# A two-step graph network on one core: earlier splits, later loads of groups 2 and 3, and the last message add ahead of a split

## The chip, the cores and the metric

The kernel runs on 1 core of one Trainium2 chip. The metric is device time in microseconds (us), the median over runs. Smaller is better.

## The reference, cut to what matters

The graph has 3125 nodes of 128 features and 53125 edges with 32 features each, sorted by destination. The layer is a residual block: layer norm and a ReLU, then two message steps, then a bias and the input added back.

```python
h = jnp.maximum(_layernorm(x, axis=-1), 0.0)
for _ in range(2):
    edge_input = concatenate([h[ei], h[ej], edge_attr], axis=-1)        # 128 + 128 + 32
    m_ij = relu(edge_input @ We1 + be1) @ We2 + be2
    h = h + segment_sum(m_ij, ej, num_segments=3125)
return x + h + bias
```

## The kernel before

The product with `We1` is taken per node and not per edge: there are two tables in device memory for each step, P (node rows times the part of `We1` for the source) and Q (times the part for the destination). An edge's hidden row is its source's P row, plus its destination's Q row, plus its own 32 features times the last part of `We1`. Nodes lie in 25 tiles of 128. For the first step they are made in 7 batches (`BATCHES`): six of 4 tiles (256 KB of a table) and one of 1 tile (64 KB).

The edges lie in 104 groups of 512, and one iteration takes U = 4 groups, so a step has 26 iterations. For every group:

- SyncE (`load_group`, L246) loads the source indices, the destination row broadcast to 64 partitions, and the edge features; then (`load_window`, L263) 64 rows of Q, into `rhs`. It waits once for all Q stores ahead of the first window of a step.
- GpSimd (`windowed_group`, L345) gathers P rows with indirect DMAs, one for each 128 edges: 4 for groups 0 and 2 of an iteration, 3 for groups 1 and 3.
- The fourth 128 edges of groups 1 and 3 get their P rows by TensorE instead (`fetch_rows`, L625): 25 matmuls of a one-hot matrix of the source (`src_onehot`, which VectorE builds at L892) with `p_parts`. These are the P rows as three bf16 parts that sum to the fp32 row. ScalarE makes the first part; `split` on VectorE (L867) makes the other two with three operations. VectorE joins the result (L899).
- ScalarE (`build_picks`) makes the one-hot matrix of the destination; TensorE (`pre_activation`, L622) multiplies it with the window of Q; VectorE adds the gathered rows (`add_gathered`, L922); ScalarE takes the ReLU; TensorE sums the messages of a group into its window of nodes (`sum_messages`, L652 and L655); VectorE adds that to `msgT` and, in the first step, the degrees to `deg_one` (`add_messages`, L934 and L936).

From the fourth iteration on, each iteration also finishes one tile of nodes of the next table (23 `LOOP_TILES`); the last two tiles (the tail) are done once the step's last message is added: TensorE multiplies them (L683, L684) for P and then Q, VectorE adds the old tables (L951), ScalarE's queue stores them. The next step's gathers wait for that P store.

Semaphores order the engines, and each engine runs its own program in the order written. Three places matter here.

1. The opening of VectorE's windowed branch. After its flag is read it waits for `ids_placed` (ScalarE has put the window numbers, with which one-hots are compared, into PSUM, L435), for `q_prod` (all Q batches are multiplied), and for three older things. It then splits batches 0 to 3 (`split_first`, L1066), builds the source one-hot of group 0 and enters `windowed_iteration` (L976). Batches 4, 5 and 6 are split inside it, after groups 0 and 1 (`SPLIT_AT`). On TensorE the first half of the fetch (12 tiles) needs 3 batches split, the second half (13 tiles) needs all 7 (`PARTS_FOR`). Its order there is: `pre_activation` of group 0, first half, `pre_activation` of group 1, second half.
2. SyncE's queue. It stores P batches 0 to 4, then loads groups 2 and 3 (six DMAs), then stores the 7 Q batches, each when ScalarE has staged it, and then loads the windows. ScalarE's own queue stores P batches 5 and 6.
3. The end of the first step on VectorE: three last message adds, with the split of tile 22 ahead of the last, then the source one-hot of the next step, then the two tail adds.

Of the kernel before, what the change touches and what calls it, by code (L numbers as in the profile page):

```python
# [8 lines left out]
STEPS = 2  # L9
# [20 lines left out]
BATCHES = [(b, min(BATCH, NODE_TILES - b)) for b in range(0, NODE_TILES, BATCH)]  # L30
# [9 lines left out]
LOOP_TILES = ITERS - LAG  # L40
# [5 lines left out]
def gnn_kernel(nc, x, src_groups, dst_groups, dst_row, src_row, group_base, edge_t, we1, be1, we2, be2, bias,  # L46
# [11 lines left out]
    with ctx:  # L58
# [3 lines left out]
        def sem(name):  # L62
            return ctx.enter_context(nc.semaphore(name))
# [87 lines left out]
        q_prod = sem("q_prod")  # L151
# [22 lines left out]
        ids_placed = sem("ids_placed")  # L174
# [39 lines left out]
        def dve_share(n):  # L214

            return n - NORM_BY_POOL if n == BATCH else n
# [12 lines left out]
        def _(sp):  # L229
# [16 lines left out]
            def load_group(s, i, u, first):  # L246
                k = i * U + u
                done = s * GROUPS + k
                if not first:
                    sp.wait_ge(gathered[u], 16 * rows_before(s, i, u))  # L250
                sp.dma_start(src_idx[:, u, :], src_groups[:, bass.ds(k, 1), :].rearrange("p g j -> p (g j)")  # L251
                             ).then_inc(idx_in[u], 16)
                if not first:
                    sp.wait_ge(dst_far_ready, done - U + 1)
                sp.dma_start(dst_rows[:, u, :],
                             dst_row[0:1, bass.ds(k * EDGE_GROUP, EDGE_GROUP)].to_broadcast([WINDOW, EDGE_GROUP])
                             ).then_inc(dstrow_in[u], 16)
                if not first:
                    sp.wait_ge(pre_done, done - U + 1)
                sp.dma_start(lhs[WINDOW:WINDOW + CE, u, :], edge_t[:, bass.ds(k * EDGE_GROUP, EDGE_GROUP)]  # L260
                             ).then_inc(window_in[u], 16)
# [21 lines left out]
                sp.wait_ge(p_staged, b + 1)  # L283
                sp.dma_start(p_v[0][:, t0:t0 + n, :], base_tab[:, t0:t0 + n, 0, :]).then_inc(p_stored[0], 16)
            for b, (t0, n) in enumerate(BATCHES):
                if b == 0:
                    for u in range(2, U):
                        load_group(0, 0, u, True)
                sp.wait_ge(q_staged, b + 1)
                sp.dma_start(q_v[0][:, t0:t0 + n, :], base_tab[:, t0:t0 + n, 1, :]).then_inc(q_stored[0], 16)  # L290
# [509 lines left out]
        def _(dve):  # L800
# [77 lines left out]
            def split_tiles(s, t, n=1):  # L878

                dve.wait_ge(first_parts, len(BATCHES) + t + 1)  # L880
                dve.wait_ge(parts_ready, len(BATCHES) + t)
                split(p_parts[s + 1][:, bass.ds(t, n), :, :], (tile_out if n == 1 else tail_out)[:, 0:n, 0, :],
                      len(BATCHES) + t)

            def build_src_onehot(s, i, u):

                if u == 0:
                    dve.wait_ge(src_spread, s * ITERS + i + 1)
                if not (isinstance(i, int) and s == 0 and i == 0):
                    dve.wait_ge(rows_fetched, U * (s * ITERS + i) + u - U + 1)  # L890
                t0, t1 = FETCH[u]
                nc.vector.tensor_tensor(src_onehots[u // SPREAD][:, t0:t1, :],  # L892
                                        src_ids[u // SPREAD].unsqueeze(1).to_broadcast([P, t1 - t0, P]),
                                        node_ids[:, t0:t1, :].bitcast(bf16), ALU.is_equal).then_inc(src_onehot_ready, 1)
# [8 lines left out]
            def build_sum_onehot(s, i, u, first):  # L903

                k = i * U + u
                if not first:
                    dve.wait_ge(msgs_summed, s * GROUPS + k - U + 1)
                nc.vector.tensor_tensor(onehot[:, u, :, :],  # L908
                                        rel[:, bass.ds(k, 1), :].rearrange("p g j -> p (g j)").unsqueeze(2)
                                        .to_broadcast([P, TILES, WINDOW]),  # L910
                                        window_ids_ps.unsqueeze(1).to_broadcast([P, TILES, WINDOW]),
                                        ALU.is_equal).then_inc(sum_onehot_built, 1)
# [63 lines left out]
            def windowed_iteration(s, i, first, tile, first_tile=False, last=False):  # L976
                opening = first and s == 0
                for u in range(U):
                    closing = last and s < STEPS - 1
                    if closing and SPREAD <= u + 1 < U:  # L980
                        if u == SPREAD:
                            dve.sem_inc(src_onehot_ready, U - SPREAD)
                    elif u < U - 1 and not (opening and u == 1) and not (first and s > 0 and u + 1 < SPREAD):
                        build_src_onehot(s, i, u + 1)
                    build_sum_onehot(s, i, u, opening)
                    if u >= 1 or not first:
                        seq = s * GROUPS + i * U + u - 1
                        it = rows_before(s, i + (u >= 1), (u - 1) % U)
                        add_gathered(s, seq, it, (u - 1) % U, opening)
                    if opening:  # L990
                        split_first(SPLIT_AT[u])
                    if opening and u == 1:
                        build_src_onehot(s, i, u + 1)
                    if u == U - 1 and not last:
                        build_src_onehot(s, i + 1, 0)
                    if u == U - 1 and tile and not first_tile and s < STEPS - 1:
                        split_tiles(s, i - LAG - 1)
                    if closing and u == PE_GROUPS[-1]:
                        dve.wait_ge(rows_fetched, U * (s * ITERS + i) + U)
                        dve.sem_inc(rows_joined, 1)  # L1000
                    elif u in PE_GROUPS:
                        join_rows(s, i, PE_GROUPS.index(u))
                    if opening and u == 3:
                        dve.wait_ge(deg_ready, 1)
                    if u >= 3 or not first:
                        k = i * U + u - 3
                        add_messages(s, window_base(k), s * GROUPS + k, (u - 3) % U, opening and u == 3)
                if tile:
                    finish_tiles(s, i - LAG, first_tile)
# [64 lines left out]

            flag = outside_flag(dve)
            with dve.If(flag == 0):
                dve.wait_ge(ids_placed, 1)
                dve.wait_ge(ids_ready, 2)
                dve.wait_ge(msg_zero, 1)
                dve.wait_ge(q_prod, len(BATCHES))  # L1080
                dve.wait_ge(pool_norm_done, sum(dve_share(n) < n for _, n in BATCHES))
                split_first(range(0, 4))
                build_src_onehot(0, 0, 0)
                for s in range(STEPS):
                    if s > 0:
                        split_tiles(s - 1, LOOP_TILES, TAIL_TILES)
                        for u in range(1, SPREAD):
                            build_src_onehot(s, 0, u)
                    windowed_iteration(s, 0, True, False)
                    with dve.Fori(1, LAG) as i:  # L1090
                        windowed_iteration(s, i, False, False)
                    windowed_iteration(s, LAG, False, True, True)
                    with dve.Fori(LAG + 1, ITERS - 1) as i:
                        windowed_iteration(s, i, False, True)
                    bases = [window_base(k) for k in range(GROUPS - 3, GROUPS)]
                    windowed_iteration(s, ITERS - 1, False, True, last=True)
                    add_gathered(s, s * GROUPS + GROUPS - 1, rows_before(s, ITERS, U - 1), U - 1, False)
                    add_messages(s, bases[0], (s + 1) * GROUPS - 3, (GROUPS - 3) % U, False)
                    add_messages(s, bases[1], (s + 1) * GROUPS - 2, (GROUPS - 2) % U, False)
                    if s < STEPS - 1:  # L1100
                        split_tiles(s, LOOP_TILES - 1)
                    else:
                        keep_tail(s)
                    add_messages(s, bases[2], (s + 1) * GROUPS - 1, (GROUPS - 1) % U, False)
                    if s < STEPS - 1:
                        build_src_onehot(s + 1, 0, 0)
                    if s < STEPS - 1:
                        finish_tiles(s, LOOP_TILES, n=TAIL_TILES)
                    else:
                        finish_tail(s)  # L1110
# [52 lines left out]
```

## Time and profile before

| | us |
|---|---|
| median of 3 runs | 966.67 |
| lowest and highest of them | 966.07, 967.14 |
| the profiled execution, its own time | 963.89 |
| its span (first to last instruction) | 962.1 |

| engine | busy us | share of the span |
|---|---|---|
| TensorE (PE) | 914.5 | 95% |
| GpSimd (POOL) | 705.9 | 73% |
| VectorE (DVE) | 572.6 | 60% |
| ScalarE (ACT) | 447.4 | 47% |

The granted TensorE clock was 0.978 of full speed over the span. The busy shares are means over the opening (to about 44 us), the first step (to about 498 us) and the second step, which have different limits. GpSimd's busy time counts its gathers without the 0.3 us between two of them.

### The profile page before, as it was taken

How to read it: one execution, taken by the hardware profiler on the slowest of the kernel's cores; microseconds unless marked ns; L12 is line 12 of the kernel's file. 1: busy time of each engine (PE TensorE's matmuls, PEld its weight loads, DVE VectorE, ACT ScalarE, POOL GpSimd, SP SyncE). 2: the span in 40 equal slices, each digit the busy share in tenths (PEclk: the TensorE clock that was granted, in tenths of full speed). 3: DMA queues.
4: the chain of work that ended last, by engine and by line, in shares of the span. 5: the costliest groups of instructions: out<-in, count | busy, mean ns of one | idle time of the engine just before them, and what ended most of it. 6: DMA issues, size and time to landing. Idle time of an engine off the chain costs nothing.

```text
span 962.1 us, 25543 instructions
## 1 busy us (share of the span) xinstructions
PE 914.5 (95%) x6555; PEld 701.3 (73%) x6555; DVE 572.6 (60%) x1285; ACT 447.4 (47%) x889; POOL 705.9 (73%) x754
## 2 busy tenths in 40 slices
PE   5799999999999999999989999999999999999997
PEld 5477777777777777777767677777777777767775
DVE  7766566566566666665655555655555556556554
ACT  5544444454354354444434444444453544444533
POOL 6777777777777777777637777777777777777774
PEclk9799999999999999999979999999999999999998
DMA  6544444444444444444424444444444444444442
GB/s 190 147 104 110 110 111 116 111 114 114 108 115 112 111 117 110 112 114 112 113 65 106 110 104 113 108 113 104 115 109 108 108 110 110 110 104 114 109 108 58
DMA packets 118470, 106.72 MB, mean 111 GB/s; under 512 B 53654, under 2 KB 86812, under 8 KB 118444
## 3 DMA queue, kind: packets, MB, share of 16 engines
q0 software_dynamic: 23328, 47.82, 20.4%
q1 hardware_dynamic: 81820, 52.42, 20.3%
q10 hardware_dynamic: 13296, 6.17, 2.2%
q8 instruction: 12, 0.20, 0.1%
q14 instruction: 14, 0.11, 0.0%
HBM read 98.11 MB, written 8.19 MB: 110 GB/s over the span
## 4 chain that ended last, share of the span: by engine, by line
PE 49%; DMA 28%; POOL 9%; issue 8%; DVE 4%; ACT 1%; DVEq 1%; SPq 0%; POOLq 0%; ACTq 0%
PE bank L632 22%; DMA gath<-p_tab,src_idx 20%; PE bank L622 10%; PE bank L652 9%; DMA src_idx<-src_groups 9%; POOL gath L350 8%; PE bank L655 2%; PE bank L693 2%; PE bank L694 1%; DVE act_in L922 1%; PE bank L573 1%; PE bank L640 1%; DVE rest L872 0%; SPq L251 0%; DVE src_onehot L892 0%
## 5 line engine op out<-in xcount | busy, mean ns | idle before, releaser
L350 POOL DMA_INDIRECT gath<-p_tab,src_idx x729 | 689.6, 946 | 244.6 <-issue 193.2
L632 PE MATMUL bank<-p_parts,src_onehot 128*128 128x384 bf16 x1300 | 235.2, 333 | 9.9 <-DVE gath L899 4.7
L632 PE MATMUL bank<-p_parts,hT 128*128 128x384 bf16 x1275 | 229.2, 331 | 2.1 <-DVE gath L899 1.4
L922 DVE TENSOR_TENSOR act_in<-bank,gath 128x512 f32<-128x512 f32 x208 | 142.3, 684 | 145.0 <-DMA gath<-p_tab,src_idx 102.8
L473 ACT ACTIVATE act_in<-act_in 128x512 f32<-128x512 f32 x208 | 129.8, 624 | 208.4 <-DVE act_in L922 204.0
L622 PEld LDWEIGHTS bank<-rhs,lhs 97*128 97x128 f32 x1664 | 215.2, 193 | 13.9 <-issue 0.8
L622 PE MATMUL bank<-rhs,lhs 97*128 97x128 f32 x1664 | 221.8, 276 | 0.0
L652 PE MATMUL bank<-onehot,act_in 128*128 128x64 f32 x1664 | 209.0, 268 | 1.7 <-DVE msgT L936 1.6
L652 PEld LDWEIGHTS bank<-onehot,act_in 128*128 128x128 f32 x1664 | 202.6, 192 | 2.2 <-issue 1.9
L632 PEld LDWEIGHTS bank<-p_parts,src_onehot 128*128 128x128 bf16 x1300 | 123.7, 101 | 93.1 <-issue 8.9
L463 ACT ACTIVATE lhs<-dst_rows,window_neg 64x512 f32<-64x512 int32 x208 | 148.2, 712 | 86.0 <-DVE tile_out L972 51.8
L632 PEld LDWEIGHTS bank<-p_parts,hT 128*128 128x128 bf16 x1275 | 121.0, 99 | 79.3 <-issue 5.4
L468 ACT ACTIVATE lhs<-lhs 64x512 f32<-64x512 f32 x208 | 131.1, 630 | 77.0 <-PE bank L655 70.1
L892 DVE TENSOR_TENSOR src_onehot<-bank,node_ids 128x1536 bf16<-128x1536 bf16 x104 | 102.6, 988 | 52.2 <-PE bank L640 40.4
L892 DVE TENSOR_TENSOR hT<-bank,node_ids 128x1536 bf16<-128x1536 bf16 x102 | 99.7, 978 | 0.1
L899 DVE TENSOR_REDUCE gath<-bank 128x128 f32<-128x384 f32 x103 | 56.9, 553 | 55.9 <-PE bank L632 50.9
L908 DVE TENSOR_TENSOR onehot<-rel,bank 128x256 f32<-128x256 f32 x208 | 84.6, 407 | 0.0
L936 DVE TENSOR_TENSOR msgT<-msgT,bank 128x64 f32 x208 | 43.8, 210 | 55.5 <-PE bank L652 23.9
L501 ACT ACTIVATE p_parts<-tile_out 128x128 f32 (+1 forms) x23 | 7.1, 309 | 119.6 <-DVE tile_out L959 119.6
L934 DVE TENSOR_TENSOR deg_one<-deg_one,bank 1x64 f32 x104 | 21.3, 205 | 48.0 <-DVE gath L899 42.3
L655 PE MATMUL bank<-ident,deg_cols 64*1 64x64 f32 x208 | 28.0, 214 | 0.0
L697 PE MATMUL bank<-w,msg_tile 128*128 128x128 f32 x46 | 11.0, 321 | 14.7 <-ACT msg_tile L480 13.6
(88 smaller groups left out, 317.9 us busy)
## 6 DMA issues: line engine op xcount, KB each, us to landing
dst_rows<-dst_row SPq DMA_DIRECT2D x208, 128.0 KB
lhs<-edge_t SPq DMA_DIRECT2D x208, 64.0 KB
gath<-p_tab,src_idx POOLq DMA_INDIRECT x729
rhs<-q_tab SPq DMA_DIRECT2D x208, 32.0 KB
src_idx<-src_groups SPq DMA_DIRECT2D x208, 2.0 KB
q_tab<-base_tab SPq DMA_DIRECT2D x6, 256.0 KB, 3.0
p_tab<-tile_out ACTq DMA_DIRECT2D x23, 64.0 KB
q_tab<-tile_out ACTq DMA_DIRECT2D x23, 64.0 KB
```

Of the source, the lines that this page charges most:

```text
L350: nc.gpsimd.indirect_dma_start(gath[:, u, j, :], None, p_tab[s], bass.IndirectOffsetOnAxis(ap=src_idx[:, u, j:j + 1], axis=0)).then_inc(ga ...
L463: nc.scalar.activation(picks, dst_rows[:, u, :], ACT.Abs, bias=window_neg[:, bass.ds(k, 1)]).then_inc(dst_far_ready, 1)
L468: nc.scalar.activation(picks, picks, ACT.Relu, bias=1.0, scale=-1.0, accum_out=deg_cols[:, u:u + 1] if s == 0 else None).then_inc(picks_bu ...
L473: nc.scalar.activation(act_in[:, u, :, :], act_in[:, u, :, :], ACT.Relu).then_inc(relu_done, 1)
L622: last = nc.tensor.matmul(bank[PRE_BANK[u]][:, j * C:(j + 1) * C], lhs[:, u, j * P:(j + 1) * P], rhs[:, u, :], start=True, stop=True)
L632: last = nc.tensor.matmul(fetched, src_onehots[u // SPREAD][:, t, :], p_parts[s][:, t, :, :].rearrange("p k c -> p (k c)"), start=(t == 0) ...
L652: last = nc.tensor.matmul(m[:, 0:WINDOW], act_in[:, u, j, :], onehot[:, u, j, :], start=(j == 0), stop=(j == TILES - 1))
L655: last = nc.tensor.matmul(m[0:1, WINDOW:2 * WINDOW], deg_cols[:, u:u + 1], ident[0:WINDOW, 0:WINDOW], start=True, stop=True)
L892: nc.vector.tensor_tensor(src_onehots[u // SPREAD][:, t0:t1, :], src_ids[u // SPREAD].unsqueeze(1).to_broadcast([P, t1 - t0, P]), node_ids ...
L899: nc.vector.tensor_reduce(gath[:, PE_GROUPS[f], TILES - 1, :], fetched.rearrange("p (k c) -> p c k", k=PARTS), AX.X, ALU.add).then_inc(row ...
L908: nc.vector.tensor_tensor(onehot[:, u, :, :], rel[:, bass.ds(k, 1), :].rearrange("p g j -> p (g j)").unsqueeze(2) .to_broadcast([P, TILES, ...
L922: nc.vector.tensor_tensor(act_in[:, u, :, :].rearrange("p j c -> p (j c)"), bank[PRE_BANK[u]][:, :], gath[:, u, :, :].rearrange("p j c -> ...
```

## The change

VectorE's waits for `ids_placed` and `q_prod` move from ahead of the first split to just ahead of the first operation that compares with the window numbers (`build_sum_onehot` of group 0 in the first step). SyncE issues the loads of groups 2 and 3 behind the third Q store instead of ahead of the first. At the end of the first step the split of tile 22 (`LOOP_TILES - 1`) goes behind the last message add, ahead of the next step's source one-hot.

```diff
             for b, (t0, n) in enumerate(BATCHES):
-                if b == 0:
+                if b == 3:
                     for u in range(2, U):
                         load_group(0, 0, u, True)
                 sp.wait_ge(q_staged, b + 1)
...
                         build_src_onehot(s, i, u + 1)
+                    if opening and u == 0:
+                        dve.wait_ge(ids_placed, 1)
+                        dve.wait_ge(q_prod, len(BATCHES))
                     build_sum_onehot(s, i, u, opening)
...
             with dve.If(flag == 0):
-                dve.wait_ge(ids_placed, 1)
                 dve.wait_ge(ids_ready, 2)
                 dve.wait_ge(msg_zero, 1)
-                dve.wait_ge(q_prod, len(BATCHES))
                 dve.wait_ge(pool_norm_done, sum(dve_share(n) < n for _, n in BATCHES))
                 split_first(range(0, 4))
                 build_src_onehot(0, 0, 0)
...
                     add_messages(s, bases[1], (s + 1) * GROUPS - 2, (GROUPS - 2) % U, False)
-                    if s < STEPS - 1:
-                        split_tiles(s, LOOP_TILES - 1)
-                    else:
+                    if s == STEPS - 1:
                         keep_tail(s)
                     add_messages(s, bases[2], (s + 1) * GROUPS - 1, (GROUPS - 1) % U, False)
                     if s < STEPS - 1:
+                        split_tiles(s, LOOP_TILES - 1)
                         build_src_onehot(s + 1, 0, 0)
```

## Rows read from the trace of the kernel before

**Rows 1.** Waits of TensorE, 44.1 to 491 us: total, times, longest.
```profile
PE bank L632 <- DVE p_parts L876: 1.2, 1, 1.2
```

**Rows 2.** The chain that ended last, in order of time: start, us, what.
```profile
495.72 1.84 DMA p_tab<-tail_out
```

**Rows 3.** Timeline of GpSimd: start us, us, engine line op, [idle before <-releaser].
```profile
26.35 1.16 POOL L350 DMA_INDIRECT gath<-p_tab,src_idx  x1 [7.70 <-DMA p_tab<-base_tab]
...
498.41 0.94 POOL L350 DMA_INDIRECT gath<-p_tab,src_idx  x1 [13.35 <-DMA p_tab<-tail_out]
...
951.93 0.94 POOL L350 DMA_INDIRECT gath<-p_tab,src_idx  x1 [0.30 <-issue]
```

**Rows 4.** Timeline of VectorE, the opening.
```profile
28.55 0.69 DVE L872 TENSOR_TENSOR rest<-base_tab,p_parts 128x512 f32<-128x512 f32 x1 [7.39 <-ACT bank L435]
...
36.29 1.88 DVE L892 TENSOR_TENSOR src_onehot<-bank,node_ids 128x1536 bf16<-128x1536 bf16 x2
...
43.74 0.29 DVE L876 TENSOR_TENSOR p_parts<-rest,p_parts 128x128 bf16<-128x128 f32 x1
```

**Rows 5.** Timeline of ScalarE: the first part of the fourth batch.
```profile
24.76 0.63 ACT L396 ACTIVATE p_parts<-base_tab 128x512 bf16<-128x512 f32 x1
```

**Rows 6.** Timeline of TensorE, the opening.
```profile
34.44 0.39 PE L640 MATMUL bank<-ident,fetch_ids 128*128 128x128 bf16 x2
34.62 2.02 PE L622 MATMUL bank<-rhs,lhs 97*128 97x128 f32 x8
37.39 4.00 PE L632 MATMUL bank<-p_parts,src_onehot 128*128 128x384 bf16 x12 [0.74 <-DVE src_onehot L892]
41.18 1.67 PE L622 MATMUL bank<-rhs,lhs 97*128 97x128 f32 x8
44.09 2.29 PE L632 MATMUL bank<-p_parts,src_onehot 128*128 128x384 bf16 x13 [1.24 <-DVE p_parts L876]
```

**Rows 7.** Timeline of SyncE's queue: issue start us, us of issuing.
```profile
19.48 0.51 SPq L251 DMA_DIRECT2D src_idx<-src_groups  x1
...
22.89 5.99 SPq L290 DMA_DIRECT2D q_tab<-base_tab  x7
32.24 4.20 SPq L266 DMA_DIRECT2D rhs<-q_tab  x4
```

**Rows 8.** DMA issues, 0 to 60 us: count, KB each, median us from issue to landing.
```profile
q_tab<-base_tab SPq DMA_DIRECT2D x6, 256.0 KB, 3.0
p_tab<-base_tab SPq DMA_DIRECT2D x5, 256.0 KB, 2.3
...
p_tab<-base_tab ACTq DMA_DIRECT2D x1, 64.0 KB, 4.9
...
q_tab<-base_tab SPq DMA_DIRECT2D x1, 64.0 KB, 3.2
```

**Rows 9.** Windows: stretch us, engines' busy time, then PEclk, DMA share, GB/s.
```profile
24.00:26.00 2.00, 2.00 (x18) 1.93 (x17) 0.00 (x0) 2.00 (x5) 0.00 (x0) 1.00 0.99 301
...
42.00:44.00 2.00, 0.85 (x6) 0.65 (x4) 1.93 (x7) 0.77 (x2) 1.50 (x2) 0.89 0.47 107
...
494.00:495.00 1.00, 1.00 (x4) 0.70 (x3) 0.00 (x0) 0.00 (x0) 0.00 (x0) 0.50 0.00 0
```

**Rows 10.** Timeline of VectorE, the end of the first step.
```profile
490.64 0.20 DVE L936 TENSOR_TENSOR msgT<-msgT,bank 128x64 f32 x1
...
491.81 0.21 DVE L934 TENSOR_TENSOR deg_one<-deg_one,bank 1x64 f32 x1 [0.18 <-PE bank L655]
492.29 0.22 DVE L936 TENSOR_TENSOR msgT<-msgT,bank 128x64 f32 x1 [0.27 <-issue]
492.43 0.95 DVE L892 TENSOR_TENSOR src_onehot<-bank,node_ids 128x1536 bf16<-128x1536 bf16 x1
495.26 0.42 DVE L951 TENSOR_TENSOR tail_out<-bank,base_tab 128x256 f32<-128x256 f32 x1 [1.88 <-PE bank L684]
```

**Rows 11.** Timeline of TensorE, the end of the first step.
```profile
492.57 0.49 PE L683 MATMUL bank<-w,msgT 128*128 128x128 f32 x2 [0.89 <-DVE msgT L936]
```

## The prediction

> **What bounds the kernel now.** I read the waits of TensorE over the first step first, then the chain that ended last in order of time, then the timelines of the opening and of the end of the first step, engine by engine. From 44.1 to 491 us TensorE has one wait, of 1.2 us, right at the start, for the last of VectorE's splits [rows 1]. After it the first step is an unbroken row of matmuls: whatever second half of the first fetch starts at 44.09 earlier, the end of the first step comes earlier by as much, and nothing in between gives it back. Between the steps one chain runs: last message add on VectorE, tail matmuls, tail add at 495.26, the P store that lands at 495.72 + 1.84, the first gather at 498.41 [rows 2, 3, 10]. From there GpSimd sets the time: 364 gathers start between 498.41 and 951.93, that is 363 steps of 1.249 us, which is the gather's 0.94 and the 0.30 between two of them [rows 3]. So the second step has a fixed length and hangs on its first gather alone. The change can only pay, or cost, at two places: at 44.09 and between 491.4 and 495.3.
>
> **The opening, VectorE's side.** The first split starts at 28.55 after an idle of 7.39 that ended with ScalarE's copy of the window numbers [rows 4]. That wait goes. What is late next for the splits is ScalarE's own first part of each batch: one comes every 1.0 us from 22.4 on, the fourth at 24.76 + 0.63 = 25.4 [rows 5]. Four splits take 36.29 - 28.55 = 7.74, or 1.94 each [rows 4], slower than the parts come. From about 22.5 they end at 22.5 + 7.74 = 30.2. Then VectorE meets a new wait: the source one-hot needs TensorE's spread of the indices, 34.44 + 0.39 = 34.83 [rows 6], which the change does not move, since TensorE still waits for the window numbers and for ScalarE. So of the 6 us that the splits gain, VectorE keeps 36.29 - 34.87 = 1.42. All that follows on it (two one-hots, the compare one-hot, batches 4, 5, 6) has the same length, and the last split ends at 43.74 + 0.29 - 1.42 = 42.6. The two waits in their new place are long met (28.5 against 36.6) and cost nothing. By VectorE alone, the second half could start at 42.65 and not at 44.09: a gain of at most 1.4.
>
> **The opening, the Q stores.** The six loads of groups 2 and 3 stand between 19.48 and 22.89, where SyncE would otherwise wait for the first staged Q batch; they cost nothing there [rows 7]. Behind the third store they stand in the way: stores one to three go at 22.9, 23.9 and 24.9 and end at 25.3, the loads take 22.89 - 19.48 = 3.4, so the fourth store is issued at 28.7, where the last one starts now (22.89 + 5.99 - 0.55 = 28.33). Four stores then remain: 3 x 256 KB + 64 KB. The rows bound when the last lands. A store takes 3.0 to land with traffic ahead of it [rows 8], so the fourth lands at 31.7; the other 576 KB (590 kB) at 301 GB/s, the rate of a stretch with busy queues [rows 9], take 2.0: the last lands at 33.7. Now it lands at 28.33 + 3.2 = 31.5 [rows 8]. I take 2.2 later. Low end: 2.3 to landing, as the P stores on this queue, and the same rate, 28.7 + 2.3 + 2.0 = 33.0, 1.5 later. High end: 4.9 to landing, as the store that had such loads beside it, and then the present spacing of 1.0, 36.6, 5.1 later.
>
> The Trainium skill, "DMA: Bandwidth & Descriptors", section "Anatomy of one DMA", puts a DMA at a fixed 2.0 us and its bytes over 436 GB/s. Taking the last four stores for one transfer of 852 kB, an estimate by that page is 28.7 + 3.95 = 32.6, 1.1 later than now, and the sum below would be about 2.0 and not 1.5. The trace is slower than that figure (301 GB/s, 3.0 to landing for 262 kB where the page gives 2.6), so I stay with the rows.
>
> **The opening, TensorE's side.** Windows load behind the last Q store: SyncE issues the first at 32.24, 0.7 after the landing, and TensorE's first product started at 34.62, straight behind the spread, so the window took 2.4 at most [rows 6, 7]. The P store that lands in 1.84 is the nearest row below [rows 2]. I take 2.2: issue at 33.7 + 0.75 = 34.45, landing 36.65. Here the change adds a wait: TensorE stands in front of the first product from 34.8 on, and the first half of the fetch is queued behind it. The product takes 1.9 at the half clock (38.55), the first half 41.18 - 37.39 = 3.8 (42.35). The second product started at 41.18 and took 1.67 because the clock rose near 42.5: it was 0.89 over 42 to 44 and had been at 0.50, which is 1.2 of 2.4 GHz [rows 6, 9]. At full clock it takes 0.9, so it ends at 43.3. The second half starts there, not at VectorE's 42.65: the gain is **0.8**. If the clock should rise later, the product takes 1.7 and ends at 44.05: gain 0. If Q lands by the low end (or the clock rises sooner), VectorE's 42.65 decides: 1.4. With the high end: 36.6 gives a window at 39.5, first half from 41.4 to 45.2, second product to 46.1 or 46.9: a loss of 2 to 2.8.
>
> GpSimd's first gather waited until 26.35 for the P stores of ScalarE's queue, of which the 64 KB one took 4.9 with the loads beside it [rows 3, 8]. Without them it should land in 2.3 to 3, and gathers start 1.5 to 2 sooner. I cost this at nothing: no row of the first step waits on a gather [rows 1], and it covers TensorE's earlier start. Groups 2 and 3 get their indices by 30, and GpSimd comes to them at 33 or later; if that cover were gone, their load time of some 2 us would show in gathers that have no waiter.
>
> **The end of the first step.** The last degree add at 491.81 was released by TensorE, 0.18 after the split ended [rows 10], so the split ahead of it held nothing back and moving it is worth 0 by itself. But between this degree add and its message add stand 0.48 from start to start with 0.27 marked as issue; the steady pattern has `msgT` 0.13 to 0.14 behind. The pause hangs on nothing the profile shows. It may sit at a place in the instruction stream, and then with three instructions moved from ahead of it to behind, it falls on the split. Bounds: 0 and 0.35; I take **0.35**, as nothing at that place waits for data. The split itself (0.85) now delays the source one-hot (0.95), which has 1.88 idle behind it before the tail add [rows 10]: covered, 1.0 spare.
>
> There is a second part. TensorE idles 0.89 before the tail matmuls at 492.57 [rows 11] and the clock is 0.50 over 494 to 495 [rows 9]: the P half takes 2.7 (492.57 to 495.26). At full clock it would take about half. The change brings it 1.15 earlier, so more of it may lie ahead of the fall; but then the cover shrinks, and VectorE, with split and one-hot, is free only 1.8 after the message add. The gain is bounded by 0 and 2.7 - 1.8 = 0.9; I take **0.35**, since when the clock falls differs between executions.
>
> **Sum.** 0.8 + 0.35 + 0.35 = 1.5. The profiled execution is 963.89 (span 962.1 and 1.8 around it), 2.8 below the median of the runs, and would become 962.4; the median goes from 966.67 to **965.2**.
>
> **Rivals.** A, the forecast, chance 0.48: 1.0 to 1.9 faster, 964.8 to 965.7.
>
> B, the Q stores are hidden and VectorE decides, chance 0.25: 1.4 at the opening, 0.35 and 0.5 or so at the end, 2.2 to 2.7 faster, 964.2. For it: the stores of P on the same queue landed in 2.3. Against: they had no loads in front. The skill's figure above leads here.
>
> C, the change does not do what it says, chance 0.17: the earlier splits end in a wait for the spread, and TensorE is held by its window, so that the second half starts at 43.8 to 44.1 as now. What is left is the end of the step: 0.3 to 0.7 faster, 966.2.
>
> D, the late Q stores take over, chance 0.10: the loads, 192 KB of row data for each group, hold some DMA engines, and the stores behind them land late. From a last landing at about 34.5 the opening gains nothing; at the high end of 36.6 it loses 2.5, less 0.35 at the end: 968.8. For it: the 4.9 of rows 8. Against: that store also had Q batch 0 behind and a P batch ahead of it.
>
> **Numbers.** A measurement here can tell about 0.2% (1.9 us) from no change. Faster by more than that: all but a little of B (0.22) and the fast edge of A with a spread of the median (0.12): 0.34. Slower: the worse end of D and its like, 0.08. Same: 0.58. The range takes in B and C and the near end of D: 963.4 to 967.4; A by itself is 964.6 to 965.9.
>
> **What would show it.** First split at 22.5 to 23; an idle of 4 us on VectorE before the source one-hot at 34.9; SyncE's fourth Q store at 28.7; TensorE idle of 1.5 to 2 before its first product at about 36.7; second half of the fetch at 43.3 (42.65 in B, 44 in C, later in D), with its wait put down to the first product or window and not to a split; first gather near 24.5; `msgT` 0.14 behind the last degree add; last gather still 453.5 behind the first of the second step. Wrong would be: a wait of TensorE inside the first step, or a second step of another length.

## The result and the profile after

The changed kernel takes **963.2 us** (median of 7 runs, 962.54 to 963.28), the kernel before 966.73 (7 runs). The ratio is 0.9961, 95% interval 0.9952 to 0.9971: 3.5 us faster, which is clear of noise. The forecast was 965.2 with a range from 963.4: right in sign, too small by more than half, and the result lies just below the range.

The two profiled executions do not show these 3.5 us. The first trace of the kernel before took 963.89, the one of the changed kernel 963.23: 0.66 apart. So the first thing to find out was what the trace of before did not show. First, the rows of after that answer to those of before.

VectorE, the opening of the changed kernel (timeline: start, us, engine line op, idle before and its releaser):

```profile
23.09 0.69 DVE L872 TENSOR_TENSOR rest<-base_tab,p_parts 128x512 f32<-128x512 f32 x1 [1.51 <-ACT p_parts L396]
...
34.99 1.89 DVE L892 TENSOR_TENSOR src_onehot<-bank,node_ids 128x1536 bf16<-128x1536 bf16 x2 [3.93 <-PE bank L640]
...
42.46 0.29 DVE L876 TENSOR_TENSOR p_parts<-rest,p_parts 128x128 bf16<-128x128 f32 x1
```

Against [rows 4] the first split comes 5.46 us sooner, and what releases it is now ScalarE's first part. Then VectorE idles 3.93 until TensorE has spread the indices, and 1.3 us are left of the gain at the last split (43.74 to 42.46).

SyncE's queue and TensorE, the same stretch:

```profile
23.14 2.38 SPq L290 DMA_DIRECT2D q_tab<-base_tab  x3
25.57 0.55 SPq L251 DMA_DIRECT2D src_idx<-src_groups  x1
...
28.91 2.72 SPq L290 DMA_DIRECT2D q_tab<-base_tab  x4
35.06 4.20 SPq L266 DMA_DIRECT2D rhs<-q_tab  x4
```

```profile
34.56 0.39 PE L640 MATMUL bank<-ident,fetch_ids 128*128 128x128 bf16 x2
37.50 2.08 PE L622 MATMUL bank<-rhs,lhs 97*128 97x128 f32 x8 [2.54 <-DMA rhs<-q_tab]
39.37 4.05 PE L632 MATMUL bank<-p_parts,src_onehot 128*128 128x384 bf16 x12
43.20 1.20 PE L622 MATMUL bank<-rhs,lhs 97*128 97x128 f32 x8
44.24 2.28 PE L632 MATMUL bank<-p_parts,src_onehot 128*128 128x384 bf16 x13
```

The fourth Q store goes at 28.91, and the first window load at 35.06, 2.8 later than before [rows 7]. TensorE's first product now waits 2.54 for it and starts at 37.50 instead of 34.62 [rows 6]. From there TensorE has no gap. The second half of the fetch starts at 44.24, where it stood before (44.09). What TensorE lost in front, it no longer waits for behind.

VectorE and TensorE at the end of the first step of the changed kernel:

```profile
491.96 0.21 DVE L934 TENSOR_TENSOR deg_one<-deg_one,bank 1x64 f32 x1 [0.97 <-PE bank L655]
492.10 0.20 DVE L936 TENSOR_TENSOR msgT<-msgT,bank 128x64 f32 x1
492.23 0.27 DVE L872 TENSOR_TENSOR rest<-tile_out,p_parts 128x128 f32<-128x128 f32 x1
...
493.05 0.95 DVE L892 TENSOR_TENSOR src_onehot<-bank,node_ids 128x1536 bf16<-128x1536 bf16 x1
494.13 0.42 DVE L951 TENSOR_TENSOR tail_out<-bank,base_tab 128x256 f32<-128x256 f32 x1
```

```profile
492.36 0.49 PE L683 MATMUL bank<-w,msgT 128*128 128x128 f32 x2 [0.53 <-DVE msgT L936]
492.78 0.48 PE L684 MATMUL bank<-be,deg_one 1*128 1x128 f32 x2
...
494.02 0.80 PE L683 MATMUL bank<-w,msgT 128*128 128x128 f32 x2
```

The message add follows the degree add by 0.14 and not by 0.48 [rows 10]. The P half of the tail (492.36 to 494.1) ran at full clock, 0.48 for a pair where the half clock takes 0.79 or 0.80. The tail add comes 2.03 behind the message add instead of 2.97, with no idle left ahead of it. GpSimd's second step has kept its length:

```profile
497.29 0.94 POOL L350 DMA_INDIRECT gath<-p_tab,src_idx  x1 [12.07 <-DMA p_tab<-tail_out]
...
950.75 0.94 POOL L350 DMA_INDIRECT gath<-p_tab,src_idx  x1 [0.30 <-issue]
```

That is 453.46 from first to last gather, against 453.52 [rows 3]. The whole difference between these two executions (first gather 1.12 earlier) is made at the end of the first step; 0.5 of it is lost again at the very end, where the clock fell a little sooner. Of the 1.12 only the pause, 0.35, can be put down to the edit. The rest, the tail at a higher clock, comes and goes with either order of the adds: over all traces of this case, the tail add comes 2.04 to 3.28 behind the last message add with the old order (11 traces) and 2.02 to 3.20 with the new one (7 traces).

### The profile page after: what moved, and what is told of

Its sections match the earlier page's. It is cut to its first block, busy times and chain, and to the rows that moved or that the text cites. A ratio compares the mean times of both kernels' runs of the same rounds, so it can differ in the third digit from the quotient of the medians.

```text
span 961.4 us, 25543 instructions
## 1 busy us (share of the span) xinstructions
PE 910.6 (95%) x6555; PEld 700.0 (73%) x6555; DVE 572.6 (60%) x1285; ACT 447.8 (47%) x889; POOL 706.1 (73%) x754
## 4 chain that ended last, share of the span: by engine, by line
PE 49%; DMA 26%; issue 9%; POOL 8%; DVE 4%; DVEq 2%; SPq 1%; POOLq 1%; ACT 1%; ACTq 0%
PE bank L632 23%; DMA gath<-p_tab,src_idx 17%; PE bank L622 10%; PE bank L652 9%; POOL gath L350 8%; DMA src_idx<-src_groups 8%; PE bank L655 2%; PE bank L693 2%; PE bank L694 1%; DVE act_in L922 1%; DVEq L927 1%; DVE src_onehot L892 1%; PE bank L573 1%; PE bank L640 1%; DVE gath L899 1%
```

## The experiments

All changes are against the kernel before if nothing else is said. Ratios are to the kernel before on the same chip. Its median was 966.32 beside e1 to e4, 966.05 beside e5 to e8, 967.45 beside e9 to e12 and 966.70 beside e13 to e16, so an expectation in microseconds is to be held against the difference from before and not against the bare time.

**A second trace of before, and each edit alone.** Theory E: the gain is made at the end of the first step. Theory O: in the opening.

> The unchanged kernel once more, for a second trace of it. Its first profiled execution took 963.89 us, 2.8 below the median of its timed runs (966.73), while the changed kernel's took 963.23, at its median. Theory E (the gain is made at the end of the first step): a trace near 966.7 us differs from the first one there, with the first gather of the second step later than 498.4, by a longer stretch at the half clock. Theory O (the gain is made in the opening): it differs ahead of 44.1 us. Time 966.7 by both, ratio 1.000 within 0.001.

> Only the two waits of VectorE moved. Theory E: the window loads stay at 32.2 us, so the second half of the first fetch starts at 42.7 instead of 44.1, and this comes through whole: 1.4 us faster, 965.3 (and more where the clock changes level elsewhere at the end of the first step). Theory O: 2.5 to 3.5 faster, 963.2 to 964.2.

> Only the loads of groups 2 and 3 moved behind the third Q store. Both theories: the last Q store lands near 34.3 us, TensorE's first product starts near 37.4 and the second half of the fetch near 44.2. Theory E: 0 to 0.2 us slower, 966.7 to 966.9. Theory O: at least 1 us faster, through the earlier P stores and gathers (first gather near 25).

> Only the last message add put ahead of the split of tile 22. Theory E: the pause of 0.35 us between the two adds is gone and the tail matmuls start earlier relative to the fall of the clock, 1.1 us in a trace like the first one and up to 3.5 in the timed runs: 963.2 to 965.6. Theory O: 0 to 0.4 us faster, 966.3 to 966.7.

The edits are the three parts of the diff shown ahead: e2 has the two waits, e3 has

```diff
-                if b == 0:
+                if b == 3:
```

and e4 has the split of tile 22 behind the last add.

| kernel | ratio | 95% interval | us from before |
|---|---|---|---|
| e1, unchanged | 1.0005 | 0.9996 to 1.0013 | +0.5 |
| e2, waits | 0.9978 | 0.9969 to 0.9986 | -2.1 |
| e3, loads | 0.9975 | 0.9966 to 0.9985 | -2.4 |
| e4, add | 0.9993 | 0.9985 to 1.0002 | -0.7 |

Theory E falls: the add alone gives 0.7, not told from nothing by itself, and e3 was expected at no gain and gives 2.4. Theory O has the place, but its reason for e3 (earlier gathers) is not in the traces, as no matmul of the first step waits for a gather. The second trace of the unchanged kernel (966.2 us) shows the reason. TensorE in e1:

```profile
35.20 2.02 PE L622 MATMUL bank<-rhs,lhs 97*128 97x128 f32 x8
37.94 2.11 PE L632 MATMUL bank<-p_parts,src_onehot 128*128 128x384 bf16 x12 [0.71 <-DVE src_onehot L892]
39.88 1.06 PE L622 MATMUL bank<-rhs,lhs 97*128 97x128 f32 x8
44.65 3.66 PE L632 MATMUL bank<-p_parts,src_onehot 128*128 128x384 bf16 x13 [3.71 <-DVE p_parts L876]
```

and its windows (stretch, busy us of PE, PEld, DVE, ACT and POOL, then the granted clock, DMA share, GB/s):

```profile
38.00:41.00 3.00, 2.94 (x20) 2.04 (x20) 2.83 (x6) 0.00 (x0) 2.32 (x3) 1.00 0.44 102
41.00:44.00 3.00, 0.00 (x0) 0.00 (x0) 2.90 (x7) 0.21 (x1) 2.16 (x2) 1.00 0.43 99
44.00:47.00 3.00, 2.35 (x8) 1.17 (x9) 1.43 (x3) 1.75 (x4) 2.38 (x3) 0.51 0.47 135
```

Here the clock was at full (2.4 GHz) already for the first half of the fetch: 12 matmuls in 2.11 us and not in 4.00 [rows 6]. That saves nothing, since the second half waits for VectorE's last split anyway. It only lengthens TensorE's idle from 1.24 to 3.71 us. At the end of this idle the clock falls to half (0.51), and the second half takes 3.66 us where it took 2.29 in the first trace. These matmuls are on the path that sets the end of the first step: the last degree add comes at 493.74,

```profile
493.74 0.21 DVE L934 TENSOR_TENSOR deg_one<-deg_one,bank 1x64 f32 x1 [0.18 <-PE bank L655]
```

which is 449.09 behind the start of the second half, against 491.81 - 44.09 = 447.72 in the first trace [rows 6, 10]. The 1.37 between the two is the 3.66 less 2.29. The first trace was the luckier kind of execution: its clock rose late, its idle was short, and the clock held.

The Trainium skill, "TensorE: Matmul & The Clock Gate", section "Part 1: The HAM clock gate", says that the throttled state is the default and that the ratio is set by how busy the engine has been recently; the traces agree, with full clock behind an idle of 1.24 and half clock behind one of 3.71.

The trace of e3 shows why later Q stores help. TensorE:

```profile
36.90 2.08 PE L622 MATMUL bank<-rhs,lhs 97*128 97x128 f32 x8 [1.91 <-DMA rhs<-q_tab]
38.77 3.07 PE L632 MATMUL bank<-p_parts,src_onehot 128*128 128x384 bf16 x12
41.67 1.06 PE L622 MATMUL bank<-rhs,lhs 97*128 97x128 f32 x8
44.38 2.29 PE L632 MATMUL bank<-p_parts,src_onehot 128*128 128x384 bf16 x13 [1.65 <-DVE p_parts L876]
```

The late window moves TensorE's idle from behind the first half to ahead of it, where the clock is at half anyway and nobody is kept. What is left ahead of the second half is 1.65 us, and the clock holds (2.29). e2 shortens the same idle from its other end, by earlier splits:

```profile
43.20 2.29 PE L632 MATMUL bank<-p_parts,src_onehot 128*128 128x384 bf16 x13 [1.41 <-DVE p_parts L876]
```

This is **theory C**: two edits, one idle. For e2 it is seen in one execution only, the fastest of its 12 (961.84, its median 963.64, its slowest 966.02), so that its other executions keep the clock too is not shown.

**Do the two edits overlap, and does the idle pay by itself?**

> The changed kernel with the loads of groups 2 and 3 back in their old place: waits moved and add first. Theory C (the kernel before loses 2 to 4 us to TensorE's idle of up to 3.7 us ahead of the second half of the first fetch, since the clock then falls and the second half runs at the half clock; each of the two edits of the opening ends this by its own way): the two edits of the opening overlap. This kernel keeps the 1.4 us shorter VectorE chain of e2 and adds e4's 0.5: 963.1, about the changed kernel's 963.2. Rival A (the two edits of the opening add up, and the sum is capped elsewhere): at least 1 us slower than the changed kernel, 964.2 or more.

> Waits moved, add first, and the loads of groups 2 and 3 behind all seven Q stores. By theory C the late Q stores of the changed kernel (first product at 37.5 instead of 34.9) are a cost that only the half clock of the first half hides; here the last Q store lands near 31.5, the first product starts near 35 and the first gather near 25.5, and VectorE's chain decides: second half at 42.8 to 43.2. 962.3 to 963.0 if TensorE's idle ahead of it (1.4 to 2.5 us) doesn't bring the clock down, 963 to 964.5 if it does in some executions. Rival A: as e5.

> The kernel before, with 22 matmuls of 128x128 fp32 (identity by identity, into a PSUM bank that nothing uses then) added between the second product and the second half of the first fetch, nothing else. Theory C: TensorE's idle there falls from 3.7 to some 1.3 us, the clock stays at full through the second half, and this kernel is faster than the one before though it does more: 963.5 to 965, with the second half in 2.3 us instead of 3.7 to 4.3. Rival A: it is the same or slower, 966.3 to 968.

> The kernel of e6 with the first fetch of groups 0 and 1's rows waiting for each batch's split by itself and not for 3 and then 7 batches. Theory C: the second half starts as soon as batch 4 is split (near 39 to 41) and only its last matmul waits for batch 6 (42.8), so what follows it starts near 43.1 instead of 45.2: 2 us faster than e6, 960.5 to 961.5. Rival A: 0 to 1 us faster than e6.

e5 is the changed kernel with `b == 0`. e6 is the changed kernel with the loads taken out of the loop and put behind it:

```diff
+            for u in range(2, U):
+                load_group(0, 0, u, True)
             flag = outside_flag(sp)
```

e7 adds

```diff
+                        if u == 1:
+                            for _ in range(22):
+                                nc.tensor.matmul(bank[5][:, 0:P], ident[:, :], ident[:, :], start=True, stop=True)
                         if u < SPREAD:
                             pe.wait_ge(parts_ready, PARTS_FOR[u])
```

and e8 is e6 with, in place of that wait, one inside `fetch_rows`:

```diff
                 for t in range(*FETCH[u]):
+                    if by_batch and (t == FETCH[u][0] or t % BATCH == 0):
+                        pe.wait_ge(parts_ready, t // BATCH + 1)
```

Ratios: e5 0.9971 (0.9961 to 0.9981), 2.8 faster; e6 0.9958 (0.9945 to 0.9971), 4.1 faster; e7 1.0011 (1.0002 to 1.0019), 1.1 slower; e8 0.9957 (0.9944 to 0.9970), 4.2 faster.

e5's loss against the changed kernel stays inside the intervals, so it does not decide. e6's gain came as said, but not its course: SyncE came to the first window load only at 34.30, the first product started at 36.65 and not near 35, and the idle ahead of the second half was 0.47 and not 1.4 to 2.5, so e6 does not try whether a longer idle would bring the clock down. e7 missed, and by its time it is what rival A said: the filler took 5.1 us and not 2.4, each of its matmuls being two in the trace, and pushed the second half to 45.4, though this then ran in 2.28. Four of its 11 runs took 967.4 to 969.3, which its one trace (966.04) does not explain. e8's gain over e6 was expected at 2 us in each execution; its trace has it (second half at 41.97 instead of 43.10), its median has 0.3. The filler was cut to size, and a sharper test added, the kernel before with a wait more.

> As e7, but 14 added matmuls instead of 22. In e7 they took 5.1 us and not 2.4 (each is two in the trace), which pushed the second half from 44.5 to 45.4, though it then ran at full clock (2.28). 14 take 3.2 and end near 43.8, ahead of the last split (44.3). Theory C: the second half starts near 44.4 as in the kernel before, and takes 2.3 instead of 3.7 to 4.3; time 963.8 to 965.2. Rival A (the half clock after the idle is not the cost): 966.0 to 966.7.

> The kernel before with one wait more and nothing less: TensorE's first product waits for the source one-hot of group 0, so that it starts at 37.4 and not at 34.8 and TensorE's idle ahead of the second half shrinks. Theory C: this later start is all that the moved loads (e3) did; first half to 43.0, second product to 43.9 or 44.6, second half near 44.6 at full clock: 963.7 to 964.7, 2 us faster through an added wait. Rival A: as the kernel before or slower, 966.3 to 967.5; then e3's gain came from the earlier P stores and gathers.

> The changed kernel without the reordered add: waits and loads moved. Theory C: opening as in the changed kernel (second half at 44.2, full clock); the end of the first step as in the kernel before, with the pause of 0.35 us between the last two adds: 0.3 to 1.2 us slower than the changed kernel, 963.5 to 964.4. Rival A: equal to the changed kernel within 0.2.

> The changed kernel once more, on the chip of e9 to e11 and for a second trace. All theories: 962.9 to 963.5; theory C: second half of the fetch at 44.0 to 44.4 in 2.3 us, no idle of TensorE over 1 us ahead of it.

e10's whole edit:

```diff
+                    if first and s == 0 and u == 0:
+                        pe.wait_ge(src_onehot_ready, 1)
                     pre_activation(s, i, u, first and s == 0)
```

| kernel | ratio | 95% interval | us from before |
|---|---|---|---|
| e9, 14 added matmuls | 0.9986 | 0.9977 to 0.9995 | -1.4 |
| e10, one wait added | 0.9980 | 0.9971 to 0.9989 | -1.9 |
| e11, waits and loads moved | 0.9975 | 0.9966 to 0.9984 | -2.4 |
| e12, the change | 0.9966 | 0.9954 to 0.9978 | -3.3 |

TensorE in e10:

```profile
37.95 2.07 PE L622 MATMUL bank<-rhs,lhs 97*128 97x128 f32 x8 [2.43 <-DVE src_onehot L894]
39.82 4.05 PE L632 MATMUL bank<-p_parts,src_onehot 128*128 128x384 bf16 x12
43.66 1.17 PE L622 MATMUL bank<-rhs,lhs 97*128 97x128 f32 x8
44.76 2.29 PE L632 MATMUL bank<-p_parts,src_onehot 128*128 128x384 bf16 x13
```

A kernel that does the same work with one wait more, and nothing earlier that its trace shows, is 1.9 us faster; one that does more work (e9) is 1.4 us faster. The filler and second half of e9:

```profile
42.80 3.29 PE L719 MATMUL bank<-ident 128*128 128x128 f32 x28
45.93 2.28 PE L632 MATMUL bank<-p_parts,src_onehot 128*128 128x384 bf16 x13
```

Rival A said "as the kernel before or slower" of e10 and falls there. e9 is weaker: rival A allowed it up to 0.7 us of gain, which is inside the interval (0.5 to 2.2), and in its trace the filler ended at 46.1, behind the last split (45.1), and so held up the second half once more. And e11 settles the overlap: the waits alone give 2.1, the loads alone 2.4, both together 2.4 (1.5 to 3.3) and not 4.5. In e11's trace the clock rose sooner than expected, so its second half started at 43.27 and not at 44.2; in e12's it started at 44.03, as expected. The reordered add seems to bring the rest: 0.9 between e11 and e12 on one chip, 0.7 alone. Each of the two differences lies inside the noise; what the traces show of it is the pause of 0.35.

**How often does the kernel before lose the clock?** Rival F: the first trace was the common case, and the difference lies elsewhere.

> The unchanged kernel, a third trace. Theory C says that most executions show the second half of the first fetch (13 matmuls) behind an idle of TensorE of over 3 us and at the half clock for 3 us or so (3.6 to 4.3 us for the 13 instead of 2.3), and that such executions take 965.5 or more, while one without it takes 964 to 965. Rival F (the first trace is the common case, and the 2.8 us between it and the median lie outside the opening): 13 matmuls in 2.3 us at any time of the execution.

> The unchanged kernel, a fourth trace. Theory C, as in e13: at least two of the three looks with the second half at 3.6 to 4.3 us. Rival F: at most one.

> The unchanged kernel, a fifth trace. Theory C, as in e13: second half at 3.6 to 4.3 us behind over 3 us of idle, 965.5 or more. Rival F: 2.3 us.

> The kernel of e8 once more, for a second trace and more timed runs: 961.5 to 962.8, ratio 0.9945 to 0.997. By theory C its first fetch never waits over 1.5 us ahead of the second half, so its traces show 13 matmuls in 2.3 us and its runs spread less than 2 us; a second half at the half clock would speak against it.

The second half in e13, e14 and e15:

```profile
44.56 4.34 PE L632 MATMUL bank<-p_parts,src_onehot 128*128 128x384 bf16 x13 [3.71 <-DVE p_parts L876]
```

```profile
44.80 2.29 PE L632 MATMUL bank<-p_parts,src_onehot 128*128 128x384 bf16 x13 [2.76 <-DVE p_parts L876]
```

```profile
44.53 2.29 PE L632 MATMUL bank<-p_parts,src_onehot 128*128 128x384 bf16 x13 [1.27 <-DVE p_parts L876]
```

One trace of three and not two: the count missed, and "at most one" is what rival F said. Its other half, that the difference lies outside the opening, falls with e13, which lost the clock there. The link between idle and clock held in each execution. With the opening of before there are six traces:

| trace | idle ahead of the second half | its 13 matmuls | from their start to the last degree add | this execution, us |
|---|---|---|---|---|
| first, before | 1.24 | 2.29 | 447.72 | 963.89 |
| e15 | 1.27 | 2.29 | 447.73 | 964.33 |
| e14 | 2.76 | 2.29 | 447.73 | 964.73 |
| e1 | 3.71 | 3.66 | 449.09 | 966.20 |
| e4 (its add moved) | 3.70 | 4.34 | 450.38 | 966.36 |
| e13 | 3.71 | 4.34 | 450.28 | 969.62 |

The fourth column settles the cost. In the 12 other traces of this case the clock holds, and the stretch is 447.71 to 447.73 in every one of them, with any of the edits. So the idle of 3.7 us costs 1.4 to 2.7 us, all of it behind the idle, and nothing in the first step gives it back. The end of that stretch in e13:

```profile
494.84 0.21 DVE L934 TENSOR_TENSOR deg_one<-deg_one,bank 1x64 f32 x1 [0.18 <-PE bank L655]
```

Executions that keep the clock take 963.9 to 964.7, those that lose it 966.2 or more. (e13 also spent 2.6 us more than the first trace behind its last gather, at the half clock.) Of the 34 timed runs of before beside e1 to e4, 4 lie at or below 965.05 and the rest at 965.5 to 967.5, which fits the second kind. A single time is not a trace, so that most of the timed runs lose the clock at this place is inferred from their times and not seen. Three things keep this open. The traces are no fair sample: the first one, e14 and e15 are faster than every timed run of before beside them (lowest 966.07 and 965.89), and e2, e3 and e12 were traced in their fastest execution. Other stretches vary as well, in all kernels: the tail by up to 1.3 us, the second step from first to last gather from 453.35 to 454.64. And how the 2.8 us between the first trace and the median divide among these stretches was not measured. What is measured without this inference is that edits of the opening alone (e2, e3, e10, e11) bring 1.9 to 2.4 us.

e16 gave 0.9961 (0.9948 to 0.9975), second half in 2.28 in its trace, runs from 962.06 to 964.00. The best variant (e8 and e16) is thus 3.8 to 4.2 us faster than before, and not told apart from e6 (4.1) or from the change (3.3 to 3.5).

## Why the prediction was wrong

By its own steps:

- **What bounds the kernel**: held. TensorE has no wait in the first step behind the second half, and in the first trace of the changed kernel GpSimd's second step kept its 453.5 us. It is not as fixed as said, though: it was 454.57 in the second trace of the change (e12), and 454.11 and 454.36 in two of before (e14, e13).
- **VectorE's side**: held. First split at 23.1 (said: 22.5 to 23), an idle of 3.9 ahead of the source one-hot at 34.99 (said: 4 us, 34.9), last split ended at 42.75 (said: 42.6).
- **Q stores**: the direction held, the size was short. The fourth store went at 28.91 (said 28.7), but the window load at 35.06 and not 34.45, and the product at 37.50 and not 36.65. The estimate by the Trainium skill ("DMA: Bandwidth & Descriptors", "Anatomy of one DMA — SWDGE (gpsimd) path") had the last landing at 32.6; with 0.75 to the window load that is 33.35, 1.7 too early here. That section's figure is for DMAs that GpSimd issues, and these stores went on SyncE's queue.
- **First gather**: said 24.5, was 25.53, 0.8 sooner than before and not 1.5 to 2. The 64 KB P store on ScalarE's queue took 3.7 to land and not 2.3 to 3. It cost nothing, as was said: no matmul of the first step waits for a gather.
- **TensorE's side, for that one trace**: said 43.3, was 44.24, a gain of 0.8 that was not there, since the window came 0.85 later than said.
- **The step that failed** is the term of 0.8 for the opening, and with it the sum: the opening was priced from an execution in which the clock held, and the result was carried over to the median as if all executions were like it. In three of the six traces with the opening of before, the cost of its idle is not the idle but the half clock behind it, 1.4 to 2.7 us. I weighed an earlier rise of the clock only as something that would help the changed kernel. In the kernel before it hurts, as it turns 1.24 us of idle into 3.7. The opening is worth 2.4 (e11, interval 1.5 to 3.3) and not 0.8, though in the traces the second half of the fetch starts no earlier than before (44.24 and 44.03 against 44.09). The hint stood in the numbers: the profiled execution was 2.8 us below the median of the runs, and the sum only subtracted this instead of asking which term it was.
- **The end of the first step**: the pause of 0.35 between the two adds went as said. All traces with the old order have 0.48 from start to start (the first one, e1 to e3, e7, e9 to e11, e13 to e15), all with the new order 0.14 (the changed kernel, e4 to e6, e8, e12, e16). The pause did not fall on the split, as was thought, but went away. The clock part was 0.94 in that trace (2.97 to 2.03 from the message add to the tail add) and not 0.35, but it is not shown to be the change's: e2 and e3, with the old order, have 2.04 too, and e6, with the new one, has 3.20. The cover shrank as said, to no idle at all ahead of the tail add in that trace. Together 0.7 was said; 0.7 (e4) and 0.9 (e11 to e12) was measured, neither clear of noise, so that the sum of this part came out right is in part luck.
- **The rivals**: B came nearest in time (964.2) but for another reason, since VectorE did not decide in the changed kernel. C had the course of the opening: TensorE held by its window, the second half at about 44.1 as before. It missed the price (0.3 to 0.7 faster), as it too left out the clock behind the idle. D did not come: the late Q stores that I feared are, alone, a gain of 2.4 us.

## What to carry to other kernels

Ask of an idle stretch of TensorE not only who ends it but what the matmuls behind it then cost: here an idle of 3.7 us brought 1.4 to 2.1 us more for the 13 matmuls behind it. Where TensorE must wait, try to let it wait before its work and not in the middle, so that it meets the next dependency with a shorter gap; here a late transfer (e3) and even an added wait (e10) made the faster kernel. And if the profiled execution lies apart from the median by more than the effect you forecast, take a second trace of the same kernel, or price the step for both kinds of execution; and compare stretches between two fixed instructions over several traces before you credit a stretch to an edit.

## What the runs showed of the hardware

- The clock's rise in the opening differs between executions of one kernel: the first half of the same fetch, 12 matmuls, took 2.11 us (e1, e4, e13), 3.06 (e14) or 4.00 (the first trace, e15). Idles of 1.24 to 2.76 kept the clock at full for what follows, those of 3.70 and 3.71 did not.
- A pause of 0.35 us between two VectorE instructions without a data wait sits at a fixed place of the program: it is in all 11 traces with the old order, and moving three instructions from ahead of the pair to behind it took it away in all 7 with the new one. What causes it was not tried.
- Four stores (832 KB) queued behind six loads: SyncE issued them from 28.91, and the first load that waits for their landing could go at 35.06.
